# Softmax sums of a graph-attention router: look-ups and payments spread among the products of expert pieces

**Profiler page.** The page is one execution under the profiler, slowest core; times in us unless marked ns, Lnnn a source line. Parts: engine busy times, 40 slices in busy tenths (PEclk is TensorE's granted clock), DMA queues, the critical chain, the costliest instruction groups (busy, mean ns, idle before and its releaser), DMA issues. The chain is left out here.

```text
span 8906.3 us, 152400 instructions
## 1 busy us (share of the span) xinstructions
PE 6611.8 (74%) x39657; PEld 5023.2 (56%) x39738; DVE 5995.8 (67%) x17133; ACT 4004.3 (45%) x10487; POOL 5968.8 (67%) x6173
## 2 busy tenths in 40 slices
PE   0000056666999937898999898898898898899888
PEld 0000055555666613565665896796797797555565
DVE  9599955554455538687895765765666677777536
ACT  1140055552222226555663564565465465455443
POOL 5777767777777767577776776776677674677200
PEclk9999988777999969999998999999999997899999
DMA  1100033334200012344442563564564465222315
GB/s 64 59 1 1 1 107 112 112 112 124 65 15 24 11 60 88 105 111 110 110 110 80 169 183 110 159 183 120 150 183 129 142 183 159 54 59 58 61 56 160
DMA packets 608039, 869.33 MB, mean 98 GB/s; under 512 B 195496, under 2 KB 462425, under 8 KB 606172
## 3 DMA queue, kind: packets, MB, share of 16 engines
q0 software_dynamic: 251152, 474.87, 20.4%
q1 hardware_dynamic: 237771, 245.75, 8.4%
q10 hardware_dynamic: 118272, 138.97, 5.4%
HBM read 716.00 MB, written 149.52 MB: 97 GB/s over the span
## 5 line engine op out<-in xcount | busy, mean ns | idle before, releaser
L583 POOL DMA_INDIRECT p_layers_place<-nodesC,p_msg_edges x2640 | 2519.8, 954 | 956.5 <-issue 680.3
L743 PE MATMUL p_layers_bank<-p_layers_hots,p_layers_near 128*128 128x128 f32 x11904 | 1751.9, 291 | 263.7 <-ACT p_layers_near L761 67.7
L743 PEld LDWEIGHTS p_layers_bank<-p_layers_hots,p_layers_near 128*128 128x128 f32 x11904 | 1499.0, 197 | 563.4 <-issue 346.8
L641 DVE TENSOR_TENSOR h<-h,p_layers_bank 128x256 f32 x2976 | 1253.0, 421 | 729.4 <-PE p_layers_bank L743 393.7
L761 ACT COPY p_layers_near<-p_layers_place 128x260 f32 x2976 | 995.7, 405 | 1266.4 <-SPq L117 613.9
L534 POOL DMA_INDIRECT listA<-h x782 | 793.8, 1015 | 304.0 <-issue 298.1
L583 POOL DMA_INDIRECT p_gather_rows<-xn,p_sums_edges x832 | 791.3, 951 | 270.7 <-issue 222.4
L534 POOL DMA_INDIRECT listC<-h x782 | 783.6, 1002 | 251.1 <-issue 233.8
L653 PE MATMUL p_agg_bank<-p_agg_hot,p_gather_rows 128*128 128x128 f32 x3328 | 575.7, 344 | 420.9 <-DVE p_agg_hot L632 292.7
L653 PEld LDWEIGHTS p_agg_bank<-p_agg_hot,p_gather_rows 128*128 128x128 f32 x3328 | 533.5, 252 | 460.0 <-DVE p_agg_hot L632 323.1
L534 POOL DMA_INDIRECT listD<-recD,rowD x512 | 521.8, 1019 | 217.2 <-issue 152.8
(11 more groups left out here) (521 smaller groups left out, 12963.9 us busy)
## 6 DMA issues: line engine op xcount, KB each, us to landing
agg<-blocks ACTq DMA_DIRECT2D x384, 320.0 KB
p_layers_place<-nodesC,p_msg_edges POOLq DMA_INDIRECT x2640
blocks<-h SPq DMA_DIRECT2D x98, 320.0 KB
nodesC<-p_layers_place SPq DMA_DIRECT2D x24, 896.0 KB, 4.2
part_y<-rows SPq DMA_DIRECT2D x21, 896.0 KB
h<-part_y SPq DMA_DIRECT2D x21, 896.0 KB, 10.7
hots<-gat_att_turned SPq DMA_DIRECT2D x70, 256.0 KB, 2.0
gat_in_w<-hots SPq DMA_DIRECT2D x70, 256.0 KB, 2.6
```

The lines of the kernel that those rows point to most:

```text
L583: nc.gpsimd.indirect_dma_start(out=self.rows[s][:, u, :], out_offset=None, in_=self.table, in_offset=bass.IndirectOffsetOnAxis(ap=self.nod ...
L641: nc.vector.tensor_tensor(to, to, prod, ALU.add).then_inc(self.added[u], 1)
L743: ins = nc.tensor.matmul(self.bank[u][:, f * P:(f + 1) * P], near[:, u, f * P:(f + 1) * P], self.hot[s][:, u, :], start=True, stop=True)
```

**Starting point.**

- median of three runs: 8901.94 us (8901.49 to 8903.25)
- the profiled execution: 8908.08 us
- its span in the trace: 8906.3 us
- maxima in the trace: 7618 to 8336 us
- sums in the trace: 8336 to 8780 us
- last units, gate, sum over experts: 8780 to 8906 us

**Computes.**

```python
e = leaky_relu(a_src[src] + a_dst[dst], 0.2)
e_max = segment_max(e, dst)                # "maxima"
ee = exp(e - e_max[dst])
denom = segment_sum(ee, dst)               # "sums"
agg = segment_sum(h[src] * (ee / denom[dst])[:, :, None], dst)
scores = layernorm(agg + b).reshape(M, 4, 4).mean(1)     # top 2 of 4, softmax: the share g
out = sum over experts of g * (gelu(x @ W1[e] + b1[e]) @ W2[e] + b2[e])
```

**Change tried.**

1. `windows(k)` loads the eight window numbers with one load of eight (`numbers_of`), where `windows_of` makes two of four. It stands at the start of the step, in front of the near piece.
2. `look_up` and `pay` become functions of one chunk. A piece is a generator that yields behind each product with a weight (two times for `up`, four for `down`), and `beside` puts the eight chunks of the look-up behind the products of the near piece, four and four or two by two, and the eight chunks of the payment behind those of the far piece. Where there is no piece the eight stand alone. The wait that stood before a look-up or a payment now stands behind the piece's first product.
3. The near piece, with the look-up in it, now stands ahead of `turn_hots(k+2)`. On ACT the near piece's Gelu or copy stands ahead of `keep_turned` and `exponent`.
4. On DVE `pays(k)` stands ahead of `scores(k+1)`.
5. `NEAR` and `FAR` are new tables: steps 0, 2, 4, 6, 8 have two pieces, steps 1, 3, 7, 9 only a near one, step 5 only a far one. Before, steps 0 to 3 and 6 had two.
6. `BESIDE` goes from 3 to 4: unit (2, 3) moves from the sums to the maxima and unit (3, 3) from the last stage to the sums. Maxima, sums and last have 18, 7 and 3 units, where they had 17, 7 and 4.

```diff
-EARLY, BESIDE = 3, 3
+EARLY, BESIDE = 3, 4
@@ class Tail
-    NEAR = [0, 2, 4, 6, None, 9, 10, 12, 13, 14]
-    FAR = [1, 3, 5, 7, 8, None, 11, None, None, None]
+    NEAR = [0, 2, 3, 5, 6, None, 9, 11, 12, 14]
+    FAR = [1, None, 4, None, 7, 8, 10, None, 13, None]
@@ act, group
                 if j and self.FAR[j - 1] is not None:
                     experts([(at, self.FAR[j - 1])])
+                if self.NEAR[j] is not None:
+                    experts([(at, self.NEAR[j])])
                 if k + 2 < self.ALL_STEPS:
                     keep_turned(k + 2)
                 if k + 1 < self.ALL_STEPS:
                     exponent(k + 1)
-                if self.NEAR[j] is not None:
-                    experts([(at, self.NEAR[j])])
@@ pe; down has the same yield behind each product of its own
             for f in range(FB):
                 ins = nc.tensor.matmul(self.pre[n % 2][:, 0:HW], self.w1[e][:, f, b * P:(b + 1) * P],
                                        sh.h[:, f, ds(g * GW + m * HW, HW)], start=(f == 0), stop=(f == FB - 1))
-            ins.then_inc(self.pre_done, 1)
+                if f == FB - 1:
+                    ins.then_inc(self.pre_done, 1)
+                yield
+        def beside(at, n, chunk):
+            u, steps = 0, FB if n < self.UP else self.HB
+            for m, _ in enumerate(parts(at, n)):
+                while u * steps < (m + 1) * V:
+                    chunk(u)
+                    u = u + 1
-        def look_up(k):
-            h = k % 2
-            if k:
-                pe.wait_ge(self.z_done, START + (k - 1) * 4 + 1)
-            windows = windows_of(nc, mybir.EngineType.PE, self.cw, k * V, V)
-            pe.wait_ge(self.turn_kept, START + k + 1)
-            hold(pe)
+        def windows(k):
+            return numbers_of(nc, mybir.EngineType.PE, self.cw, k * V, V, NT - 1)
+        def look_up(k, found, u):
+            if u == 0:
+                if k:
+                    pe.wait_ge(self.z_done, START + (k - 1) * 4 + 1)
+                pe.wait_ge(self.turn_kept, START + k + 1)
+                hold(pe)
+        def pay(k, found, u):
+            if u == 0:
+                pe.wait_ge(self.pay_done, START + k + 1)
@@ group
             for j in range(self.STEPS):
-                k = g * self.STEPS + j
-                after = look_up(k + 1) if k + 1 < self.ALL_STEPS else None
+                k, near, far = g * self.STEPS + j, self.NEAR[j], self.FAR[j]
+                after = windows(k + 1) if k + 1 < self.ALL_STEPS else None
+                ahead = lambda u: look_up(k + 1, after, u)
+                if after is None:
+                    piece(at, near)
+                elif near is not None:
+                    beside(at, near, ahead)
+                else:
+                    for u in range(V):
+                        ahead(u)
                 if k + 2 < self.ALL_STEPS:
                     turn_hots(k + 2)
-                if self.NEAR[j] is not None:
-                    piece(at, self.NEAR[j])
-                pay(k, windows)
-                windows = after
-                if self.FAR[j] is not None:
-                    piece(at, self.FAR[j])
+                if far is not None:
+                    beside(at, far, lambda u: pay(k, found, u))
+                else:
+                    for u in range(V):
+                        pay(k, found, u)
+                found = after
@@ dve
         for k in range(self.ALL_STEPS):
+            pays(k)
             if k + 1 < self.ALL_STEPS:
                 scores(k + 1)
-            pays(k)
```

More of the change, by code:

```diff
@@ L2655, in down, with parts @@
                                        stop=(b == self.HB - 1))
-            ins.then_inc(self.y_done, 1)
-        def piece(at, n):
-            if n < self.UP:
-                up(at, n)
-            else:
-                down(at, n - self.UP)
+                if b == self.HB - 1:
+                    ins.then_inc(self.y_done, 1)
+                yield
+        def parts(at, n):
+            return up(at, n) if n < self.UP else down(at, n - self.UP)
+        def piece(at, n):
+            for _ in parts(at, n):
+                pass
+        def beside(at, n, chunk):
[4 more added lines that the diff above has]
+                    u = u + 1
         def turn(g, last):
@@ L2706, in pay @@
-        def pay(k, windows):
-            pe.wait_ge(self.pay_done, START + k + 1)
-            for u, w in enumerate(windows):
-                for q in range(3):
-                    ins = nc.tensor.matmul(self.acc[:, ds(w * AW + self.FROM, AW)], self.hot[k % self.HOTS][:, u, :],
-                                           self.pay3[k % 2][:, q, u, :], start=False, stop=True, skip_group_check=True)
-            ins.then_inc(self.paid, 1)
-        def group(g, windows):
+        def windows(k):
+            return numbers_of(nc, mybir.EngineType.PE, self.cw, k * V, V, NT - 1)
@@ new lines, in look_up @@
+        def look_up(k, found, u):
[4 more added lines that the diff above has]
+                hold(pe)
+            ins = nc.tensor.matmul(self.pn[k % 2][:, u * 6 * HEADS:(u + 1) * 6 * HEADS], self.turned[k % 2][:, u, :],
+                                   self.node3[:, ds(found[u], 1), :, :].rearrange("p o q c -> p (o q c)"),
+                                   start=True, stop=True)
+            if u == V - 1:
+                ins.then_inc(self.nodes_done, 1)
@@ L2716, in group @@
+        def pay(k, found, u):
+            if u == 0:
+                pe.wait_ge(self.pay_done, START + k + 1)
+            for q in range(3):
+                ins = nc.tensor.matmul(self.acc[:, ds(found[u] * AW + self.FROM, AW)], self.hot[k % self.HOTS][:, u, :],
+                                       self.pay3[k % 2][:, q, u, :], start=False, stop=True, skip_group_check=True)
+            if u == V - 1:
+                ins.then_inc(self.paid, 1)
+        def group(g, found):
             at = len(MAXIMA) + g
@@ L2733, in pe @@
         turn_hots(1)
-        windows = look_up(0)
+        found = windows(0)
+        for u in range(V):
+            look_up(0, found, u)
         pe.wait_ge(self.cleared, START + 1)
         for g in range(0, NG):
-            windows = group(g, windows)
+            found = group(g, found)
         for unit in LAST:
```

8 lines of the change are left out of this document (1 added, 7 removed).

**Estimate beforehand.** The prediction took PE to bound the maxima and a circle of waits between PE and DVE the sums. Sums -62, maxima +9, last stage -4 made -57 us, giving 8845 us from the median 8901.9, range 8795 to 8895.

**After the run.** The kernel now needs 0.83% less time.

The changed kernel takes 8828.4 us (8826.5 to 8829.9), the kernel before, measured beside it, 8902.4 us (8901.5 to 8903.3). The ratio is 0.9917, 95% interval 0.9900 to 0.9934: 74 us faster. The span of the profiled execution is 8826.3 us, 80 less than the 8906.3 before.

What follows compares the result with a forecast made beforehand.

Steps and rivals of the forecast that it cites:

- The circle: Sums: look-up, scores, pays, payment, far piece, look-up take 6.03 us a step; DVE's order and the look-up's place break it.
- PE's sum for a unit: Sums: ten steps add up to 53.2 us, PE's terms plus allowances for ACT and clock, where a unit took 62.0.
- Four lone payments at 1.20: Sums, PE: of ten payments a unit, four stand alone at 1.20 us, six in a far piece at 0.75; 9.3 together.
- Window numbers at 0.5 a step: Sums, PE: loading window numbers at each step's start costs 0.5 us, bounds 0 and 0.78; 5.0 us a unit.
- ACT at 1 us a unit: Sums, `up` steps: ACT's 4.4 or 5.1 us just covered by PE's 4.3 or 5.3; 1 us taken, bounds 0 and 4.
- The clock: Sums: PE's granted clock rises from 0.89 as PE stands idle less; 1 us a unit taken, 5.5 if it stays.
- rival 2: Sums: the clock stays at 0.89 and costs in full, 31 us more, near 8876 us; chance 0.20.
- Rival 1: Sums: window numbers are hidden and the clock stays full, 42 us less, near 8805 us; chance 0.20.
- The interleaving: Sums, PE: look-ups and payments between a piece's products cost no more than queued behind it; 0 taken, up to 7.3 a unit.
- Rival 3: Sums: interleaving hides nothing, a unit takes 62.3 us, as before; the whole 8907 us; chance 0.10.
- The maxima: The moved unit's pieces add 14 us, the 4.69 us stall at the end goes (-5); +9 taken, bounds +5 and +26.
- Rival 4: Sums: a new circle through ACT, 10.1 us for two steps, 13.2 at half clock; slower, 8945 us; chance 0.07.

Runs made afterwards that it cites:

- dve_only: The kernel before with one edit, pays(k) ahead of scores(k+1) on DVE: 8803.9 us, ratio 0.9882 to the kernel before.
- one_table: The changed kernel with Exp in place of Gelu in the expert units after the maxima: 8800.2 us, ratio 0.9875 to the kernel before.
- act_old: The changed kernel with ACT's copy of the transposes and exponential ahead of the near piece again: 8851.0 us, ratio 0.9937 to the kernel before.
- no_dve: The changed kernel with scores(k+1) ahead of pays(k) on DVE again: 9031.3 us, ratio 1.0135 to the kernel before.

**Why the prediction was right, point by point.**

The forecast was 8845 us and faster; it was 8828.4, within the range. That it came so near is partly luck, since errors of opposite sign cancel: the sums gained 33 us more than forecast and the maxima lost 13 more, and inside the sums PE's terms were too high by more than ACT's was too low.

**The circle** (forecast: broken by the order on DVE and the place of the look-up). Right in the mechanism, and dve_only shows that the order alone does it: -105 us in the sums. The place of the look-up, which I named in the same sentence, isn't needed.

**PE's sum for a unit** (53.2 us; measured 48.0 in the commonest unit). Three terms were too high and one too low:
- Four lone payments at 1.20. PE's own price is 0.75: in one_table, where PE waits for none of them, all 27 that the trace shows took that. In the changed kernel 15 of 26 did, and 11, in `up` steps, took 1.17 to 1.35, eight of these right behind a wait of PE for DVE's parts, which wait for ACT's exponential. One of each:

```profile
8481.89 1.34 PE L2723 MATMUL gat_att_acc<-gat_att_pay,gat_in_w 128*128 128x20 bf16 x24 [0.28 <-DVE gat_att_pay L2864]
...
8502.24 0.75 PE L2723 MATMUL gat_att_acc<-gat_att_pay,gat_in_w 128*128 128x20 bf16 x24
```

  At 0.75 PE's sum is 1.8 us a unit less. The row of 1.20 came from a payment that PE stood waiting for; I took a price from the very circle that the change breaks.
- Look-ups at 0.56 in a near piece. Two by two inside `down` pieces this is what they cost; four by four inside `up` pieces, or queued whole, less: 0.35 to 0.4.
- Window numbers at 0.5 a step. PE's idle times by "issue" are 0.5 us at most and 9.9 us in 31 places of the stage, so 1.4 us a unit and not 5.0. The rule of the Trainium skill that I weighed (a queue of 64 instructions, "TensorE: Matmul & The Clock Gate", section "Architectural detail: the array is 16× 32×32, not 1× 128×128") would have given the better sum here: the 24 products of a payment that PE doesn't wait for take 0.75 us, which agrees with products already queued.
- ACT at 1 us a unit, where it cost 5.3. This is the step that failed, in the other direction. I had computed 4.4 and 5.1 us for ACT in `up` steps with one and two pieces and PE's 4.3 and 5.3, and called ACT just covered. ACT's numbers were nearly exact, 4.39 and 4.91. PE's were 0.9 us a step too high (7.87 for both steps together, one_table, not 9.6), for the three reasons above, and so ACT was the bound: 5.3 us a unit over PE's own pace, 37 us of the stage.

PE's own sum is thus at most 42.7 (one_table), 10.5 under the forecast; ACT took back 5.3, and 48.0 is left. The term of 1.0 for the first `down` is as forecast, and that wait is for ACT's Gelu (in one_table it is gone):

```profile
8491.34 0.28 PE L2654 MATMUL gat_att_y<-gat_att_b2s,gat_att_ones 128*128 128x256 bf16 x1 [0.96 <-ACT rows L2542]
```

**The clock** (forecast: near full, since PE stands less). 0.97 against 0.89. Right; rival 2 didn't come. Rival 1 had both of its conditions, hidden window numbers and a clock near full, and its time of 8805 wasn't reached: ACT took 37 us of the sums and the stall 16 of the maxima.

**The interleaving** (taken as 0, bounds 0 and 7.3 us a unit). PE pays some 0.2 us for eight look-ups or payments that stand among `down` products, and is spared about as much issue. Rival 3 is false as stated, for the sums fell by 95 us. One part of it is true: with all it costs, the spreading gains nothing over a piece ahead of the chunks.

**The maxima** (+14 for pieces, -5 for the stall). The pieces cost 15.5, near the forecast. The stall at the end didn't go but became one of 15.5 us. I took SP's loads for its cause because they stand beside it and didn't look at the share of the gathers' queue, which read 69.2% for 0.39 MB in the trace of before. I wrote that slower turns let POOL finish earlier; POOL's work wasn't what was late, its transfers were.

**The last stage** (-4; measured -5.2). Right. As forecast, group 6 no longer waits for ACT. Its first 21 operations in the changed kernel, which answer to the earlier trace rows, and the last transfer in the chain that ended last:

```profile
8796.97 7.39 DMA h<-part_y
...
8807.61 8.40 DVE L2948 SCALAR_TENSOR_TENSOR rows<-h,p_gat_share,rows 128x256 f32<-128x256 f32 x21 [1.27 <-issue]
```

6.11 us of waiting became 1.27, 4.8 less. The row itself names no releaser; ACT's last copy ended before 8787, and the load of stored experts stands ahead of it in the chain, so the transfer is inferred.

**Rival 4** (a circle through ACT at 10.1 us for two steps). No such circle was reached: the 9.30 us of two steps are ACT's own work without a gap. But ACT did become the bound, and for the order as it was before, act_old shows how near a wait through ACT lies: 25 us.

Two things stay open: the 2.5 us that the changed kernel gains ahead of the maxima, where nothing was edited, and how no_dve's 111 us in the sums divide between the longer ring and the lower clock. To move the exponential of two steps together, so that ACT switches half as often, wasn't tried.

**What to carry to other kernels.**

When engines wait for each other in a ring, first look at the order of two waits in the queue of the engine in it that is least busy: here two lines on DVE, 37% busy, were worth 105 us of 444, and the work on the busiest engine's sequence gave 3 more at best and cost 10 as it was made. Don't price the steps after such a ring is opened by rows from inside it, where each operation shows its uncovered length; add up every engine anew with the queued lengths, and compare them, since the next bound is the engine whose sum is largest by a few tenths. And when a transfer is late, compare the queues' share of time with their bytes before blaming the transfer issued next to it.

**What was not expected of the hardware.**

- Gathers whose entries all name one row of memory hold a DMA engine 0.74 us a packet, against 0.063 us with different rows, and hold up other transfers: a store of 256 KB issued meanwhile kept its tile for 29 us (issued at 8306.38, ACT released at 8335.61), where such stores land in 2.2 us (median) with different rows.
- Eight look-up products take 0.35 us when queued whole behind a piece, 0.56 us two by two among float32 products, and 1.08 us when nothing runs ahead of them; 24 payment products take 0.75, 0.96 and 1.17 to 1.35 us.
- A ring of waits may be paid twice (the two parts weren't separated): in no_dve the reduces went from 6.2 to 7.8 us apart while the granted clock fell from 0.89 to 0.81, in dve_only to 4.7 us apart with a clock of 0.97.
